# First mixture of a four-layer decoder: one fixed block per expert, weights fetched in pairs ahead of it, row groups asked for by ScalarE

## The edit

Blocks 0 to 31 of the first mixture now belong to experts 0 to 31, whether or not tokens chose them; the last seven blocks go to the second and further blocks of experts that need more than one. There are still 39 blocks. VectorE subtracts the first block from the need, and derives a slot from two cases. Weights lie in ten lanes of two blocks each (one in `wring`, nine in `qs` and `ks`, which the cross-attention used). Pairs 0 to 2 are asked for when the last maxima of the cross-attention are moved, pairs 3 to 9 after the cross-attention's last score products, and pairs 10 to 15 and the seven single loads when the pair of blocks that last used the lane is done. ScalarE asks for the rows of group g+2 on its own queue after it has copied group g.

```diff
 # maxima_sync, cross-attention, last step g == G - 1
+                    for p in range(3):
+                        mixtures[2].lane_sync(sp, p)
                     sp.wait_ge(loaded, LOADED)
                     sp.dma_start(scr_x.rearrange("(p k) d -> p (k d)", p=P), w[:, 0:SLOTS]).then_inc(written, 16)
...
+    W0 = 3 * 256
+    FIRST = MOES[0]["experts"]
+    LANES = 10
+    pairs0 = FIRST // 2 + -(-(blocks[0] - FIRST) // 2)
+    lanes = [wring[:, 1, :], *(qsf0[...] for i in range(2)), *(ksf0[...] for i in range(5)), *(qsf0[...] for i in range(2))]
...
+        def lane_sync(self, sp, p):
+            sp.dma_start(lanes[p % LANES].rearrange("p (o n) -> p o n", o=2),
+                         self.packed[1 + 2 * p:3 + 2 * p].rearrange("o p n -> p o n")).then_inc(pair_in[p % LANES].sem, 16)
+
+        def ahead_sync(self, sp):
+            sp.wait_ge(b_mm.sem, b_mm.at(1, G * units[1]))
+            for p in range(3, LANES):
+                self.lane_sync(sp, p)
+
+        def first_sync(self, sp):
+            m = self.m
+            sp.wait_ge(sorted_out.sem, sorted_out.at(m, self.choices * NT))
+            for g in range(self.held):
+                self.x_sync(sp, g)
+            sp.wait_ge(placed.sem, placed.at(m, 1))
+            for b in range(1, self.nb, 2):
+                p = LANES + b // 2
+                sp.wait_ge(down_mm.sem, down_mm.at(m, self.sh // 2 + b + 1))
+                if p >= pairs0:
+                    continue
+                if p < FIRST // 2:
+                    self.lane_sync(sp, p)
+                    continue
+                for i in range(min(2, self.nb - 2 * p)):
+                    extra = 2 * p + i - FIRST
+                    expert = sp.value_load(expert_of[extra:extra + 1, 0:1], ...)
+                    sp.dma_start(lanes[p % LANES][:, i * W0:(i + 1) * W0], self.packed[bass.ds(expert, 1), :, :]...)
...
 # turn_scalar, after the copy of group g
+            if self.shared and g + self.held < self.ng:
+                self.x_sync(act, g + self.held)
...
 # place_vector
+            if self.shared:
+                do(dve.tensor_scalar(need, need, 1.0, 0.0, ALU.subtract, ALU.max))
...
+            if self.shared:
+                extra, block = small(5)[:, 0:e], r1[:, :, 0:e]
+                do(dve.scalar_tensor_tensor(out=extra, in0=off, scalar=-1.0, in1=down[:, 0:e], op0=ALU.add, op1=ALU.add))
+                do(dve.scalar_tensor_tensor(out=block, in0=rank, scalar=float(P), in1=extra..., op0=ALU.is_gt, op1=ALU.mult))
+                do(dve.tensor_tensor(block, block, down[:, 33:33 + e]..., ALU.add))
+                do(dve.scalar_tensor_tensor(out=L, in0=block, scalar=float(P), in1=rank, op0=ALU.mult, op1=ALU.add))
+            else:
                 do(dve.scalar_tensor_tensor(out=L, in0=off..., scalar=float(P), in1=rank, op0=ALU.mult, op1=ALU.add))
```

More of the change, by code:

```diff
@@ L1561, in program @@
     m3 = range(3)
+    W0 = 3 * 256
+    FIRST = MOES[0]["experts"]
+    LANES = 10
+    pairs0 = FIRST // 2 + -(-(blocks[0] - FIRST) // 2)
+    qsf0, ksf0 = qs[:, :].bitcast(F32), ks[:, :].bitcast(F32)
+    lanes = [wring[:, 1, :], *(qsf0[:, 4480 + i * 2 * W0:4480 + (i + 1) * 2 * W0] for i in range(2)),
+             *(ksf0[:, i * 2 * W0:(i + 1) * 2 * W0] for i in range(5)), *(qsf0[:, i * 2 * W0:(i + 1) * 2 * W0] for i in range(2))]
+    pair_loads = [sum(1 if p < FIRST // 2 else min(2, blocks[0] - 2 * p) for p in range(i, pairs0, LANES)) for i in range(LANES)]
     sh = [4 * m["shared"] for m in MOES]
@@ L1568, in program @@
     sorted_out = counter("sorted_out", [NT, 0, 2 * NT], 16)
-    h_spill = counter("h_spill", [0, 4, 0], 16)
+    h_spill = counter("h_spill", [pair_loads[8], 4, 0], 16)
     hot = counter("hot", [m["choices"] for m in MOES])
@@ L1577, in program @@
     x_T = counter("x_T", groups)
-    loads = [[(n + m["shared"] + WS - 1 - i) // WS for n, m in zip(blocks, MOES)] for i in range(WS)]
+    loads = [[pair_loads[i - 1] if i else pair_loads[9] + 1] + [(n + WS - 1 - i) // WS for n in blocks[1:]] for i in range(WS)]
     kept = [2 * len([g for g in range(LG - PR, LG) if g % 3 == i]) for i in range(WS)]
     w_in = [counter(f"w_in{i}", [n[0], n[1] + more, n[2]], 16) for i, (n, more) in enumerate(zip(loads, kept))]
+    g_ctx = counter("lane_or_keys_in", [pair_loads[4], 1], 16)
+    l_in = counter("lane_or_trig_in", [pair_loads[5], 2], 16)
+    c_in = counter("lane_or_ctx_in", [pair_loads[6], 6], 16)
+    f_in = counter("lane_or_ternary_in", [pair_loads[7], 2], 16)
+    pair_in = [*w_in[1:], g_ctx, l_in, c_in, f_in, h_spill, w_in[0]]
     scr_kv = nc.dram_tensor("scr_kv", [PR // 2, P, 4 * S2], F32, kind="Internal").ap()
@@ L1619, in __init__, with weights @@
             self.ids = ids.rearrange("p (i w n) -> p i w n", w=2, n=self.nb)
-        def weights(self, r):
-            w, n = wslot[r % WS], self.width
+        def weights(self, b):
+            n = self.width
+            if self.shared and b < 0:
+                w = wslot[0]
+            elif self.shared:
+                w = lanes[b // 2 % LANES][:, b % 2 * W0:(b % 2 + 1) * W0]
+            else:
+                w = wslot[b % WS]
             if self.relu:
@@ L1626, in weights, with landed @@
             return w[:, 0:n], w[:, n:2 * n], w[:, 2 * n:3 * n], None
+        def landed(self, b):
+            if not self.shared:
+                return w_in[b % WS].sem, w_in[b % WS].at(self.m, b // WS + 1)
+            p = b // 2
+            lane = p % LANES
+            count = p // LANES + (1 if p < FIRST // 2 else min(2, self.nb - 2 * p))
+            return pair_in[lane].sem, pair_in[lane].at(0, count + (lane == LANES - 1))
+        def lane_sync(self, sp, p):
[21 more added lines that the diff above has]
+                    extra = 2 * p + i - FIRST
+                    expert = sp.value_load(expert_of[extra:extra + 1, 0:1], min_val=0, max_val=self.e - 1 + self.shared)
+                    sp.dma_start(lanes[p % LANES][:, i * W0:(i + 1) * W0],
+                                 self.packed[bass.ds(expert, 1), :, :].rearrange("o p n -> p (o n)")
+                                 ).then_inc(pair_in[p % LANES].sem, 16)
         def group(self, g):
@@ L1663, in sync @@
                 constant_rows(sp)
[L1664 to L1671, removed]
+            if self.shared:
+                self.first_sync(sp)
+            else:
+                sp.wait_ge(placed.sem, placed.at(m, 1))
+            for b in range(0 if self.shared else self.nb):
+                if b >= WS:
+                    sp.wait_ge(down_mm.sem, down_mm.at(m, b - WS + 1))
+                expert = sp.value_load(expert_of[b:b + 1, 0:1], min_val=0, max_val=self.e - 1)
+                sp.dma_start(wslot[b % WS][:, 0:n], self.packed[bass.ds(expert, 1), :, :].rearrange("o p n -> p (o n)")
+                             ).then_inc(w_in[b % WS].sem, 16)
                 if self.sorted:
@@ L1752, in shared_up_tensor @@
             m = self.m
-            gate, up, _, _ = self.weights(0)
+            gate, up, _, _ = self.weights(-1)
             c, cols = k % 2, hT[:, k // 2 * 512:k // 2 * 512 + 512]
@@ L1761, in shared_down_tensor @@
             m = self.m
-            last = self.weights(0)[2]
+            last = self.weights(-1)[2]
             pe.wait_ge(hid_sb.sem, hid_sb.at(m, self.sh))
@@ L1787, in up_tensor @@
             m, k = self.m, self.sh + b
-            r = b + self.shared
-            gate, up, _, _ = self.weights(r)
-            pe.wait_ge(w_in[r % WS].sem, w_in[r % WS].at(m, r // WS + 1))
+            gate, up, _, _ = self.weights(b)
+            pe.wait_ge(*self.landed(b))
             pe.wait_ge(x_T.sem, x_T.at(m, b // self.gb + 1))
@@ L1802, in down_tensor @@
         def down_tensor(self, pe, b):
-            m, last = self.m, self.weights(b + self.shared)[2]
+            m, last = self.m, self.weights(b)[2]
             pe.wait_ge(hid_sb.sem, hid_sb.at(m, self.sh + b + 1))
@@ L1848, in scalar @@
                         act.wait_ge(down_mm.sem, down_mm.at(m, self.sh // 2 + b - 1))
-                    bias = self.weights(b + self.shared)[3]
+                    bias = self.weights(b)[3]
                     for c in range(self.c):
@@ L1916, in place_vector @@
             do(dve.tensor_tensor(off, end, need, ALU.subtract))
-            do(dve.scalar_tensor_tensor(out=L, in0=off.unsqueeze(1).to_broadcast([P, NT, e]), scalar=float(P),
-                                        in1=bank(6, 0, NT * 32).rearrange("p (t e) -> p t e", e=32)[:, :, 0:e],
-                                        op0=ALU.mult, op1=ALU.add))
+            rank = bank(6, 0, NT * 32).rearrange("p (t e) -> p t e", e=32)[:, :, 0:e]
+            if self.shared:
+                extra, block = small(5)[:, 0:e], r1[:, :, 0:e]
+                do(dve.scalar_tensor_tensor(out=extra, in0=off, scalar=-1.0, in1=down[:, 0:e], op0=ALU.add, op1=ALU.add))
+                do(dve.scalar_tensor_tensor(out=block, in0=rank, scalar=float(P), in1=extra.unsqueeze(1).to_broadcast([P, NT, e]),
```

(22 more changed lines are left out.)

## What the kernel has to compute

```python
def _L0_ffn_ref(hidden_states, gate_w, shared_..., routed_gate_w, routed_up_w, routed_down_w):
    x = hidden_states.reshape(-1, h)                      # 1024 x 128
    shared_out = _swiglu(x, shared_gate_w, shared_up_w, shared_down_w)
    logits = x @ gate_w                                   # 32 experts
    topk_ids = jnp.argmax(logits, axis=-1)
    scores = jax.nn.sigmoid(jnp.max(logits, axis=-1))[:, None]
    xs = x * scores
    tokens_per_expert = jnp.zeros((E,), jnp.int32).at[topk_ids].add(1)
    order = jnp.argsort(topk_ids)
    g = _grouped_mm(xs[order], routed_gate_w, tokens_per_expert)
    u = _grouped_mm(xs[order], routed_up_w, tokens_per_expert)
    d = _grouped_mm(jax.nn.silu(g) * u, routed_down_w, tokens_per_expert)
    return (shared_out + d[jnp.argsort(order)]).reshape(b, s, h)
```

## Where the time went without the edit

| | |
|---|---|
| median of 3 runs | 1402.85 us (1401.79 to 1403.32) |
| the profiled execution: time, span | 1400.26 us, 1398.5 us |
| busy PE, DVE, ACT, POOL | 1162.0, 887.8, 711.8, 273.5 us |
| mean granted TensorE clock | 0.901 of full speed |
| chain that ended last: PE, DVE, DMA, issue | 62%, 13%, 8%, 6% |
| weights into `wring`, 32 loads of 384 KB | 4.2 us median from issue to landing |
| weights into `probs`, 8 loads of 384 KB | 4.1 us median from issue to landing |

### Its profile

How to read it: one execution, slowest core, us unless ns; L and a number is a source line. 1 busy time by engine, 2 the same in 40 slices (tenths; PEclk the granted TensorE clock), 3 DMA queues, 4 the chain that set the end, 5 groups by cost and what they waited for, 6 DMA issues and landing times.

```text
span 1398.5 us, 26578 instructions
## 1 busy us (share of the span) xinstructions
PE 1162.0 (83%) x9412; PEld 718.5 (51%) x9412; DVE 887.8 (63%) x2331; ACT 711.8 (51%) x1456; POOL 273.5 (20%) x558
## 2 busy tenths in 40 slices
PE   4988997784796499768999999999944978989994
PEld 2334344783343398555667666666634832333332
DVE  5767975335667443887676666777740166777866
ACT  3665882222633123415666665676712525646674
POOL 3522112352010265100000000000014404212220
PEclk9788999997797599989999999999966967999998
DMA  7321243893502486300000000011034834211200
GB/s 193 95 67 47 66 128 129 255 288 124 127 1 98 158 281 217 134 1 1 1 1 1 1 0 2 9 46 46 24 107 120 273 113 108 64 51 47 54 9 15
DMA packets 91620, 122.46 MB, mean 88 GB/s; under 512 B 11329, under 2 KB 69390, under 8 KB 90510
## 3 DMA queue, kind: packets, MB, share of 16 engines
q1 hardware_dynamic: 87266, 112.11, 26.2%
q0 software_dynamic: 4224, 8.66, 1.9%
HBM read 89.73 MB, written 30.02 MB: 86 GB/s over the span
## 4 chain that ended last, share of the span: by engine, by line
PE 62%; DVE 13%; DMA 8%; issue 6%; ACT 5%; POOL 3%; SPq 3%; DVEq 0%; ACTq 0%; POOLq 0%
PE ps L2641 7%; PE ps L2648 7%; PE ps L1168 7%; PE ps L2656 6%; PE ps L918 4%; PE ps L1797 3%; PE ps L927 3%; PE ps L1810 2%; PE ps L2730 2%; PE ps L1080 2%; PE ps L2737 2%; DMA probs<-in_L_ffn_w 2%; DMA wring<-in_L_ffn_w 2%; PE ps L1203 2%; PE ps L1799 2%
## 5 line engine op out<-in xcount | busy, mean ns | idle before, releaser
L1168 PE MATMUL ps<-probs,vaug 128*32 128x256 f32 (+1 forms) x1792 | 145.5, 400 | 12.1 <-ACT probs L1132 7.9
L2848 DVE CUSTOM_DVE_ANT_0 wring<-ps,probs 128x768 f32<-128x768 f32 x128 | 122.5, 957 | 46.5 <-PE ps L2641 45.9
L2807 ACT COPY qs<-ps 128x768 f32<-128x768 f32 x128 | 102.3, 800 | 90.4 <-PE ps L2648 90.4
L1123 ACT ACTIVATE probs<-ps 128x512 f32<-128x512 f32 x192 | 104.2, 595 | 64.5 <-PE ps L968 64.3
L273 POOL TENSOR_TENSOR rstd<-veps,mhalf 128x4 f32<-128x4 f32 (+2 forms) x28 | 26.5, 948 | 537.2 <-DVE veps L241 502.6
L1000 DVE TENSOR_REDUCE mx<-ps 128x2 f32<-128x1024 f32 (+1 forms) x96 | 115.4, 1219 | 18.8 <-PE ps L918 18.1
L1127 ACT ACTIVATE probs<-ps 128x512 f32<-128x512 f32 x192 | 104.7, 594 | 38.6 <-PE ps L1080 37.4
L2788 ACT ACTIVATE wring<-wring,r 128x768 f32<-128x768 f32 x128 | 120.8, 944 | 3.9 <-DVE r L2851 3.9
L2648 PE MATMUL ps<-ident,wring 128*128 128x128 f32 x768 | 110.2, 280 | 3.3 <-DVE wring L2892 3.2
L2648 PEld LDWEIGHTS ps<-ident,wring 128*128 128x128 f32 x768 | 83.4, 140 | 42.0 <-issue 35.4
L2052 POOL DMA_INDIRECT scr_y<-probs x85 | 82.1, 966 | 100.5 <-DVE probs L2006 95.2
(11 more groups left out here) (366 smaller groups left out, 2350.6 us busy)
## 6 DMA issues: line engine op xcount, KB each, us to landing
wring<-in_L_ffn_w SPq DMA_DIRECT2D x19, 768.0 KB, 6.3
wring<-in_L_ffn_w SPq DMA_DIRECT2D x32, 384.0 KB, 4.2
wring<-in_L_ffn_w SPq DMA_DIRECT2D x19, 514.0 KB, 5.2
probs<-scr_x SPq DMA_DIRECT2D x14, 256.0 KB, 4.2
qs<-scr_q SPq DMA_DIRECT2D x18, 192.0 KB
qs<-scr_qx SPq DMA_DIRECT2D x16, 192.0 KB
probs<-in_L_ffn_w SPq DMA_DIRECT2D x8, 384.0 KB, 4.1
probs<-in_L_ffn_w SPq DMA_DIRECT2D x4, 768.0 KB, 6.8
```

Source lines behind the costliest of these rows:

```text
L1123: act.activation(probs[:, s % 2, 2 * c + r, kt0 * S:(kt0 + 2) * S], bank(self.banks(3, k)[r]), ACT.Exp).then_inc(p_exp.sem, 1)
L1168: ins = pe.matmul(ps[32 * j:32 * j + 32, self.av_bank(s), q0:S], vaug[:, s % 2, kt, j, :], probs[:, s % 2, j, at:at + S - q0], start=(kt = ...
L2807: act.copy(self.pT[:, g % 2, j, :, k * P:(k + 1) * P], self.buffer("turn", i, 0, KV).rearrange("p (t n) -> p t n", n=P)).then_inc(self.out ...
L2848: dve.tensor_tensor_reduce(self.sc[:, s, :], src, self.maskb[:, u // (2 * PR), :], 1.0, -3.0e38, ALU.add, ALU.max, self.top[:, s:s + 1]).t ...
```

## Measured

Faster: a run takes 0.71% less time than it did.

The changed kernel takes 1387.91 us (median of 4, 1387.60 to 1391.43), beside 1402.32 us before (median of 4, 1399.80 to 1403.32). The ratio is 0.9929, 95% interval 0.9902 to 0.9955; on the 1402.85 us of before that is 1392.9 us. A later set of timed runs of the same kernel gave 0.9912 (0.9885 to 0.9938); the kernel before took 1399.13 us in it (median of 25).

The account below looks back on a forecast made before the run. The prediction took the first mixture's stage as bound by TensorE with weight transfers on top, five slots being too few to hide them. It summed -10.5 + 1.1 + 1.5 = -7.9 us to 1395.0 us, range 1391.0 to 1400.0.

Parts of the forecast that it names:

- 10.5 us was forecast: First mixture's 39 blocks: TensorE's waits for weights, 7.8 us for ring slots and 2.7 us for the working-tile slot, go.
- 68.0 us: Length of the first mixture's 39 blocks before the change, taken as running from 250.86 to 318.85 us.
- twenty blocks' weights asked for ahead of the stage: First mixture: these requests, with the rest at a lead of eighteen blocks or more, remove the weight waits, -10.5 us.
- +1.1 us for slots: Before the scatter of rows: two more full-width slot operations at about 0.43 us each, two narrow ones 0.2 us together.
- +1.5 us for shared transfers: 5.5 MB of early loads share transfer engines with sort-buffer fill, row scatter and first reading back; allowance without a row.
- The strongest counter-case: First mixture: ScalarE held by asking, 8 x 1.38 = 11.0 us lost, kernel about 1406 us; slower at 0.04.
- the forecast 7.9 us: Whole kernel's net gain: -10.5 us weight waits, +1.1 us slot operations, +1.5 us shared transfers.

## Looking back

### Why the prediction was right, and where it was not

**The main cause.** The change is faster because many blocks' weights are outstanding at once, so that TensorE no longer waits for any of them to land. Those waits were 10.5 us of a stage of 70.7 us, and the stage now takes 59.8 us, or 60.8 us in a second trace: 10.9 and 9.9 us gained where 10.5 us was forecast. With single loads asked for only five blocks ahead, the first five of them before the stage, and fixed experts, lanes and row requests as in the change, 6.5 us of waits came back, the stage took 66.7 us, and the whole kernel was no faster than before (ratio 0.9997, 0.9976 to 1.0018). The prediction let the stage end at 318.85 us, two blocks early, and so put it at 68.0 us; its sum does not use that length.

**Depth, not early bytes.** The prediction put the gain down to twenty blocks' weights asked for ahead of the stage and to a lead of eighteen blocks behind them, without telling the two apart. With the same ten lanes but nothing asked for before the ranking, no weights were waited for either: the stage took 61.3 us and the kernel 1390.4 us (ratio 0.9941, 0.9921 to 0.9961, beside 0.9912, 0.9885 to 0.9938, for the change in the same set of runs; the intervals overlap). A landing took 14 to 16 us there and cost nothing, since it had a lead of many blocks of 1.34 us. In that trace the stage began at 250.74 us and the next sublayer at 326.94 us, beside 254.00 and 328.12 us in the first trace of the change.

**What the prediction left out: the asking.** Before, SyncE read the expert's number between the wait and the load. That took 0.76 us out of the 4.3 us that lie between the freeing product and the slot's next use when nothing is waited for, and left 3.5 us for landings of 4.2 us (median). With numbers fixed beforehand it asked after 0.03 us, and of the 10.5 us of waits 4.0 us went while the lead was still five loads; the other 6.5 us needed the depth. Moving only the row requests to ScalarE on the kernel before left the stage at 70.1 us, so the 4.0 us are put down to the reading by elimination; no run takes the reading away alone. The Trainium skill's page "DMA: Bandwidth & Descriptors" (section "Issuing engines are not separate DMA queues") says that asking from several engines saves just the time of initiating; this trace agrees, with 70.1 beside 70.7 us.

**The later start, +1.1 us for slots and +1.5 us for shared transfers.** The prediction put 1.1 us on four added slot operations and allowed 1.5 us, without a row, for early loads that share the transfer engines with the scatter of the rows. The start moved by 3.1 us, 0.5 us more than the two terms. The slot operations cost 1.4 us (from the scaling of `h` to the operation behind the slots 3.61 us before, 4.96 us after). No run shows the other term, and its mechanism was wrong: 1.1 us came from shared-expert products at half clock from 221.0 to 224.4 us (the granted clock of 220 to 232 us is 0.86, before 0.96), and 0.4 us was already there in the cross-attention's last step. That they add up to the 1.5 us is luck. The scatter's last landing took 3.10 us instead of 2.58 us, but 3.11 us in the kernel before with the row requests alone moved, which loads nothing early, and 2.56 us with the same early loads and the row requests put back on SyncE.

**The strongest counter-case, ScalarE held up by asking.** The prediction feared up to 1.38 us for each of eight requests, the longest it had seen on SyncE. It did not happen: in the trace of the change they took 0.37 to 0.38 us each on ScalarE. With the requests put back on SyncE the stage got longer, 62.4 us, not shorter, and TensorE waited 3.2 us more for rows, since they were asked for later.

**The size of the whole.** Up to the next sublayer the trace shows 7.2 us (6.7 us in the second trace), close to the forecast 7.9 us. The other 5.4 us of the profiled difference lie in unchanged code behind the mixture. There the seven traces of before, the change and its variants, all with the same code, spread from 1055.0 to 1060.4 us, with other moments of half clock. Two traces of the change gave 1055.0 and 1056.3 us, the one of before 1060.4 us, but the kernel before with moved row requests 1057.2 us. How much of this part belongs to the change stays open, as does why the clock fell at 221 us: it fell at 227.8 us in the kernel before with the row requests alone moved, so neither early loads nor fixed experts are needed for a drop ahead of the stage, and at 226.8 us with the same early loads and the row requests put back on SyncE, where it cost this path nothing. By the ratio the change is worth 10 us of 1402.85 us (1392.9 us, inside the forecast 1391.0 to 1400.0 us), by the medians 14 us (1387.9 us, below it). The forecast of 7.9 us was low by that part, which lies outside its mechanism.

### What to carry to other kernels

When TensorE waits for weights by a microsecond or so per block, compare the lead with the landing time under load. The lead is the work that really lies between the request and the use (with five slots here three blocks and a turn of rows, 4.3 us), less the time that the asking takes. Add slots until the lead is several landings: with ten pairs a landing could take 14 to 16 us here and nothing was waited for. Before moving loads into an idle stretch, try depth alone: here it was enough (1390.4 us, beside 1387.8 us with the early loads as well, with overlapping intervals). Count what the asking engine does between the wait and the request, since a register read there comes off the lead of every load.

### What the runs showed of the hardware

- With more outstanding the rate was higher. The busy share of the transfer engines was 0.85 in the stage before, at 271 GB/s, which looks close to full; with up to ten pairs outstanding and nothing loaded before the ranking, the same engines held 390 to 416 GB/s for 19 slices of 1.8 us, some 34 us. A busy share of 0.85 was no ceiling here. The loads were twice as large, too; which of the two gives the rate is not told apart.
- The Trainium skill's page "DMA: Bandwidth & Descriptors" (section "Where 436 GB/s comes from") names about 358 GB/s, half of what a memory stack gives, as what binds transfers between HBM and SBUF, and a ceiling of 435 GB/s for the fabric. The 390 to 416 GB/s here, mostly weights out of HBM in a program on one core, lie above the first and below the second; the measurement decides.
- Reading one number into a register of SyncE ahead of a load put 0.73 us (0.76 less 0.03) between the wait and the request.
